# Decoder layer on eight cores: PE turns the second grams (masked) and the first weights, GpSimd takes beta, the last features go ahead of the grams, and first loads, masks and warm matmuls are rearranged

### Which function is being tuned?

```python
# x [16, 128, 128]: 16 steps, 128 sequences, width 128; each core has 16 sequences
def fast_weight_memory(q, k, v, beta):            # 16 heads of 64, 16 steps
    for t in steps:
        delta = beta_t * (v_t - W @ k_t)
        W = W + outer(delta, k_t)
        out_t = W @ q_t
def attn(h):                                      # h = layernorm(x)
    q, k, v, beta = split(h @ w_qkvb.T); beta = sigmoid(beta)
    q, k = elu(q) + 1, elu(k) + 1, each divided by its sum
    key_denom = sum(shifted_cumsum(k) * k); beta *= key_denom; k /= key_denom + eps
    o = SCALE * fast_weight_memory(q, k, v, beta) / (sum(cumsum(k) * q) + eps)
    return layernorm(h + o @ w_o.T)
x = x + attn(layernorm(x))
x = x + cross_attention(layernorm(x), ctx, mask, bias)   # 16 heads of 8, softmax over 128 keys
x = x + bitlinear_ffn(layernorm(x))                      # silu(gate) * up, rows rounded to 8 bits
```

### Which lines change?

Second grams (c = 1): ACT copies them as before, and PE turns them by matmuls with a right side (tri_d) that holds the causal masks, so that they come masked in PSUM; DVE reads them there and neither transposes nor masks. First weights (c = 0): DVE, not GpSimd, spreads them, PE turns them by 64 small matmuls, and ACT copies them to wt. The factor beta, 1 / (1 + e), is made by GpSimd. The last features (unit 7) go ahead of the grams of the second group of sequences. The residual xn is added into PSUM by PE, and the layer norm reads PSUM. Some additions of epsilon move from GpSimd to DVE. Queries are split 1 and 2 heads to ACT, 3 and 2 to DVE. In cross attention the masks of own heads move from DVE into the matrices of gather_heads (four matmuls in place of one), DVE takes the copies of units 3 and 6, an exp waits for its own score tile alone, and the numbers of warm matmuls change. wbeta is loaded second.

```diff
@@ -47,11 +47,14 @@
...
 NEG = -1.0e9
+Q_ACT = (1, 2)
+EPS_DVE = ((0, 0), (0, 1), (2, 1))
+GRAM_ACT = (2, 2, 4, 4)
 CONTEXT = (0, 2, 1, 3)
 ROW_FLOOR = 1e-5 * float(np.sqrt(LN_EPS))
 ROUND = 12582912.0
 WARM = 2
-START_WARM = 10
+START_WARM = 8
...
-    uses += [((kind, n), 2 + 2 * (m % 2) + k) for m, n in enumerate(CONTEXT) for k, kind in enumerate(("xk", "xv"))]
+    for m, n in enumerate(CONTEXT):
+        if m == 3:
+            uses += [(("turned",), 4)]
+        uses += [((kind, n), 2 + 2 * (m % 2) + k) for k, kind in enumerate(("xk", "xv"))]
     uses += [(("wmean",), 0), (("crow",), 0)]
     number, table = {}, {}
...
@@ -305,9 +320,9 @@
         @block.sync
         def _(sp):
             sp.dma_start(xs[:, 0, :], x[0]).then_inc(x_in[0], 16)
+            sp.dma_start(wb_s[:, :], wbeta).then_inc(wb_in, 16)
             sp.dma_start(wqk_s[:, 0:2], wqk[:, 0:2]).then_inc(wqk_in[0], 16)
             sp.dma_start(lay_s[:, :], lay).then_inc(lay_in, 16)
-            sp.dma_start(wb_s[:, :], wbeta).then_inc(wb_in, 16)
             sp.dma_start(wqk_s[:, 2:4], wqk[:, 2:4]).then_inc(wqk_in[1], 16)
             sp.dma_start(wqk_s[:, 4:8], wqk[:, 4:8]).then_inc(wqk_in[2], 16)
...
@@ -400,7 +415,7 @@
             for j in range(TILES):
                 pe.wait_ge(xn_ready, j + 1)
                 produced(nc.tensor.transpose(take(("xT", j))[:, 0:P], xn[:, j, :], id_s[:, :]), ("xT", j))
-                keep_warm(WARM, 4)
+            keep_warm(WARM, 4)
             for j in range(TILES):
                 drained(pe, ("xT", j))
...
@@ -412,8 +427,8 @@
             pe.wait_ge(kq_ones, 1)
             grams(0)
             project_qk(6)
+            project_qk(7)
             grams(1)
-            project_qk(7)
 
             def values(k):
...
+            def turn_second(*pair):
+
+                if pair[0] == 0:
+                    pe.wait_ge(gram_act, NQ + 1)
+                    pe.wait_ge(tri_ready, 1)
+                    pe.wait_ge(lay_in, 16)
+                pe.wait_ge(gram_part, pair[-1] + 1)
+                for s in range(T1):
+                    for k in pair:
+                        q = slice(32 * k, 32 * k + 32)
+                        block = DG[q, 1, s].rearrange("p e b -> p (e b)")
+                        if s < T:
+                            mm = nc.tensor.matmul(ps[q, 2, 2 * T * s:2 * T * s + 2 * T], block, tri_d[q, s, :], start=True, stop=True)
+                        else:
+                            mm = nc.tensor.matmul(p_ghs[q], block, row_b[q, :], start=True, stop=True)
+                mm.then_inc(gh_turned, 1)
+
...
@@ -462,6 +494,8 @@
                 grams(n)
             values(1)
             values(2)
+            turn_second(0, 1)
+            turn_second(2, 3)
             values(3)
             pe.wait_ge(wo_in, 16)
...
             for k in range(PAIRS // 2):
                 project_values(k)
-            pe.wait_ge(gram_act, 2 * NQ)
             pe.wait_ge(gram_dve, NQ)
...
                     drained(pe, ("vo", k, e))
+            for g in range(NG):
+                nc.tensor.matmul(p_att[g], id_s[:, :], xn[:, g, :], start=True, stop=False)
+            keep_warm(3, 1)
+            pe.wait_ge(wf_ready, 1)
+            o = take(("turned",))
+            for t in range(T):
+                for k in range(PC):
+                    q = slice(32 * k, 32 * k + 32)
+                    mm = nc.tensor.matmul(o[q, 2 * B * t:2 * B * t + 2 * B], wf[q, 0, t].rearrange("p f s -> p (f s)"), row_b[q, :],
+                                          start=True, stop=True)
+            produced(mm, ("turned",))
             for c in range(NC):
-                keep_warm((2, 2)[c], 1)
-                pe.wait_ge(wt_ready, c + 1)
+                keep_warm((2, 4)[c], 1)
+                if c == 0:
+                    drained(pe, ("turned",))
+                else:
+                    pe.wait_ge(wt_ready, 1)
                 for g in range(NG):
...
@@ -511,11 +559,9 @@
             for j in range(TILES):
                 pe.wait_ge(x1n_ready, j + 1)
                 nc.tensor.transpose(p_x1T[j], x1n[:, j, :], id_s[:, :]).then_inc(x1T_full, 1)
-                if j == 0:
-                    keep_warm(WARM, 1)
-            for j in range(TILES):
+                keep_warm(1, 1)
                 pe.wait_ge(x1T_ready, j + 1)
-                for n in range(2):
+                for n in ((1, 0), (0, 1))[j]:
                     nc.tensor.matmul(p_q[j][n], xw_s[:, 0, :], x1T[:, P * j:P * j + P], start=True, stop=True).then_inc(xq_full, 1)
             keep_warm(WARM, 1)
...
-                    keep_warm(WARM, 4 + u % 2)
+                    turned(pe, u - 2)
+                    keep_warm(1, 4 + u % 2)
...
                 g = u % GH
-                nc.tensor.matmul(p_oT[32 * g:32 * g + 32], rsel[:, :, :].rearrange("p k b -> p (k b)"),
-                                 om[:, u % 2].rearrange("p i h d -> p (i h d)"), start=True, stop=True).then_inc(oT_full, 1)
+                for h in range(HG):
+                    mm = nc.tensor.matmul(p_oT[32 * g:32 * g + 32].rearrange("p (i h d) -> p h i d", i=CT, h=HG)[:, h],
+                                          rsel_h[:, h].rearrange("p k b -> p (k b)"), om[:, u % 2, :, h, :], start=True, stop=True)
+                mm.then_inc(oT_full, 1)
 
             def begin_cross(j):
 
...
 
             scores(0)
             scores(1)
-            keep_warm(3 * WARM, 7)
+            keep_warm(2 * WARM, 7)
+            turn_probs(0)
             scores(2)
-            turn_probs(0)
             turn_probs(1)
             weigh_values(0)
...
             nc.scalar.activation(wc_s[:, D:D + 1], wc_n[:, 0:1], ACT.Copy, scale=-1.0).then_inc(wc_ready, 1)
             nc.scalar.activation(row_c[:, D:D + 1], wc_n[:, 1:2], ACT.Copy, scale=-1.0).then_inc(row_ready, 1)
             freed(nc.scalar.activation(row_c[:, 0:D], bank(("crow",))[:, 0:D], ACT.Identity, bias=wc_n[:, 1:2]), ("crow",))
+            filled(act, ("turned",))
+            freed(nc.scalar.activation(wt[:, 0].rearrange("p n t -> p t n"), bank(("turned",)).rearrange("p (t n) -> p t n", n=2 * B),
+                                       ACT.Copy), ("turned",))
...
-            for j in range(TILES):
-                act.wait_ge(xq_full, 2 * j + 1)
-                act.wait_ge(qb_ready, 1)
-                for h in range(2):
-                    last = nc.scalar.activation(Qx[:, :, h, G8 * j:G8 * j + G8],
-                                                p_q[j][0].rearrange("p (b t) -> p t b", t=T),
+            act.wait_ge(qb_ready, 1)
+            for j in range(TILES):
+                act.wait_ge(xq_full, (2, 3)[j])
+                for h in range(Q_ACT[j]):
+                    last = nc.scalar.activation(Qx[:, :, h, G8 * j:G8 * j + G8], p_q[j][0].rearrange("p (b t) -> p t b", t=T),
                                                 ACT.Identity, scale=qm[:, h:h + 1], bias=qb[:, h:h + 1])
                 last.then_inc(qx_act, 1)
 
...
                                                 bias=mx[:, u % 2, i:i + 1], scale=-1.0)
                 last.then_inc(p_ready, 1)
 
             def copy_probs(u):
+                if u in PT_DVE:
+                    return
                 act.wait_ge(pt_full, u + 1)
                 if u >= 2:
                     act.wait_ge(pv_full, u - 1)
-                nc.scalar.activation(pt[:, u % 2].rearrange("p i q -> p (i q)"), p_pt[u % 2], ACT.Copy).then_inc(pt_ready, 1)
+                nc.scalar.activation(pt[:, u % 2].rearrange("p i q -> p (i q)"), p_pt[u % 2], ACT.Copy).then_inc(pt_act, 1)
...
                 r = rstd[:, k, j:j + 1]
-                step(nc.gpsimd.tensor_scalar(r, mv[:, k, j, 1:2], LN_EPS, 1.0, ALU.add, ALU.mult))
+                if (k, j) not in EPS_DVE:
+                    step(nc.gpsimd.tensor_scalar(r, mv[:, k, j, 1:2], LN_EPS, 1.0, ALU.add, ALU.mult))
                 nc.gpsimd.tensor_tensor(r, r, half[:, 0:1], ALU.pow).then_inc(rstd_ready, 1)
...
             step(nc.gpsimd.tensor_tensor(qm[:, :], scaled_h[:, 0:HG], scaled_h[:, HG:2 * HG], ALU.add))
+            pool.wait_ge(c_in, 32)
+            nc.gpsimd.tensor_tensor(tri_d[:, :, :], tri_s[:, :, :, :].rearrange("p a t s -> p s (a t)"),
+                                    row_b.unsqueeze(1).broadcast_to([P, T, 2 * T]), ALU.mult).then_inc(tri_ready, 1)
             pool.wait_ge(half_t_ready, 1)
-            nc.gpsimd.tensor_tensor(rsel[:, :, :], rsel_b[:, :].unsqueeze(1).broadcast_to([P, T2, B]),
-                                    half_t[:, :].unsqueeze(2).broadcast_to([P, T2, B]), ALU.mult).then_inc(rsel_ready, 1)
+            step(nc.gpsimd.tensor_tensor(rsel[:, :, :], rsel_b[:, :].unsqueeze(1).broadcast_to([P, T2, B]),
+                                         half_t[:, :].unsqueeze(2).broadcast_to([P, T2, B]), ALU.mult))
+            nc.gpsimd.tensor_tensor(rsel_h[:, :, :, :].rearrange("p h k b -> p h (k b)"),
```

(135 more changed lines are left out.)

### Where does the old version spend its time?

How to read it: one execution, slowest core, us unless ns; L and a number is a source line. 1 busy time by engine, 2 the same in 40 slices (tenths; PEclk the granted TensorE clock), 3 DMA queues, 4 the chain that set the end, 5 groups by cost and what they waited for, 6 DMA issues and landing times.

```text
span 86.4 us, 2960 instructions; the slowest of 8 cores (85.5 to 86.4 us)
## 1 busy us (share of the span) xinstructions
PE 73.4 (85%) x1160; PEld 57.8 (67%) x1160; DVE 61.1 (71%) x267; ACT 56.0 (65%) x137; POOL 17.6 (20%) x57
## 2 busy tenths in 40 slices
PE   5999978998974964799799787998999999898850
PEld 5978644794953853577677777777888886496620
DVE  0330355677999999999958763989588847597950
ACT  2302789889597659986999153489988836615310
POOL 3371015500021000008205710000000006337200
PEclk9999999999999999999999999999999999999998
DMA  1788936999400001122210000000000000000001
GB/s 38 174 207 219 303 116 144 294 328 298 172 12 0 11 0 35 34 32 53 91 74 8 0 0 0 0 11 0 0 0 8 0 0 0 8 0 4 0 15 46
DMA packets 3931, 5.91 MB, mean 68 GB/s; under 512 B 1211, under 2 KB 2766, under 8 KB 3790
## 3 DMA queue, kind: packets, MB, share of 16 engines
q1 hardware_dynamic: 3550, 5.56, 22.3%
q10 hardware_dynamic: 368, 0.16, 0.7%
HBM read 5.45 MB, written 0.28 MB: 66 GB/s over the span
## 4 chain that ended last, share of the span: by engine, by line
PE 46%; DVE 33%; ACT 6%; DMA 5%; issue 4%; POOL 1%; ACTq 0%; DVEq 0%
PE ps L378 11%; PE ps L371 7%; DVE pr_s L1057 6%; PE ps L560 6%; DMA id_s<-in_ident 5%; DVE yt L1066 5%; PE ps L537 4%; PE ps L548 4%; ACT feat L678 3%; PE ps L572 3%; DVE sc L1186 3%; DVE gh L984 3%; PE ps L392 2%; PE ps L498 2%; DVE small L1024 2%
## 5 line engine op out<-in xcount | busy, mean ns | idle before, releaser
L378 PE MATMUL ps<-ones 128*128 128x128 f32 x128 | 20.6, 309 | 1.0 <-DVE ones L954 1.0
L378 PEld LDWEIGHTS ps<-ones 128*128 128x128 f32 x128 | 18.3, 218 | 2.5 <-DVE ones L954 1.0
L780 ACT ACTIVATE pb<-sc,mx 128x128 f32<-128x128 f32 x32 | 10.1, 393 | 2.6 <-DVE mx L1186 2.6
L966 DVE SCALAR_TENSOR_TENSOR KQ<-feat 128x512 f32<-128x512 f32 x8 | 5.5, 693 | 8.1 <-ACT feat L678 8.1
L1186 DVE CUSTOM_DVE_ANT_0 sc<-ps,side_r,mq 128x128 f32<-128x128 f32 x32 | 9.1, 346 | 1.7 <-PE ps L537 1.3
L678 ACT ACTIVATE feat<-ps 128x512 f32<-128x512 f32 x16 | 8.4, 592 | 2.3 <-PE ps L371 2.3
L371 PE MATMUL ps<-xT,wqk_s 128*128 128x256 f32 x32 | 8.5, 398 | 0.8 <-ACT feat L678 0.8
L371 PEld LDWEIGHTS ps<-xT,wqk_s 128*128 128x128 f32 x32 | 5.5, 189 | 2.9 <-ACT feat L678 1.5
L788 ACT ACTIVATE pt<-ps 128x512 f32<-128x512 f32 x8 | 4.8, 596 | 3.2 <-PE ps L548 3.2
L1057 DVE TENSOR_TENSOR pr_s<-yt,gm 128x15 f32<-128x15 f32 (+11 forms) x33 | 6.3, 227 | 0.1
L444 PE MATMUL ps<-ctx_s,xw_s 128*128 128x512 f32 x8 | 4.4, 629 | 1.7 <-issue 1.7
(11 more groups left out here) (164 smaller groups left out, 143.4 us busy)
## 6 DMA issues: line engine op xcount, KB each, us to landing
ctx_s<-in_ctxT SPq DMA_DIRECT2D x1, 1024.0 KB, 9.8
fw_f<-in_fw SPq DMA_DIRECT2D x1, 768.0 KB, 6.7
wqk_s<-in_wqk SPq DMA_DIRECT2D x2, 256.0 KB, 4.5
wqk_s<-in_wqk SPq DMA_DIRECT2D x1, 512.0 KB, 8.3
wv_s<-in_wv SPq DMA_DIRECT2D x1, 512.0 KB, 8.8
wo_s<-in_wo SPq DMA_DIRECT2D x1, 512.0 KB, 5.2
side_r<-side_scratch SPq DMA_DIRECT2D x2, 256.0 KB
tri_s<-in_tri SPq DMA_DIRECT2D x2, 128.0 KB, 6.8
```

The costliest lines, as they stand in the source:

```text
L378: nc.tensor.matmul(ps[:, k, 0:P], ones[:, :], ones[:, :], start=True, stop=True)
L780: last = nc.scalar.activation(pb[:, u % 2, i, :], sc[:, u % 2, i, :], ACT.Exp, bias=mx[:, u % 2, i:i + 1], scale=-1.0)
L966: nc.vector.scalar_tensor_tensor(out=KQ[:, u // PC, :, SLOTS[u % PC]].rearrange("p b a t -> p b (a t)"), in0=ex[:, u % 2, :].rearrange("p ...
```

### How long did it take before?

| | |
|---|---|
| median of 3 runs | 89.83 us (89.67 to 89.91) |
| profiled execution | 88.25 us, its span 86.4 us |
| cores' spans | 85.5 to 86.4 us, granted clock 0.991 to 1.0 |
| PE busy | 73.4 us (85%) |
| PE weight loads busy | 57.8 us (67%) |
| DVE busy | 61.1 us (71%) |
| ACT busy | 56.0 us (65%) |
| POOL busy | 17.6 us (20%) |
| chain that ended last | PE 46%, DVE 33%, ACT 6%, DMA 5%, issue 4% |

### What happened to the run time?

Slower: a run takes 5.9% more time than it did.

The changed kernel takes 94.49 us (median of 4 runs, 94.09 to 96.55) against 89.87 us before: ratio 1.0594, interval [1.0413, 1.0775]. It is slower by 4.6 us, where 3.4 us less were forecast.

A forecast was written before the change was run, and what follows sets the result against it. It took the solve on DVE, PE's queue to the attention output and the cross attention pipeline as successive bounds. Gains of 0.5 + 0.6 + 0.4 + 0.2 + 1.7 = 3.4 us gave 86.4 us, range 84.6 to 88.4.

The forecast's parts named there:

- The limit passes from the vector engine to the matrix engine: Attention output: once the solve is shorter, PE's queue instead of DVE sets it, so it comes only about 0.5 us earlier.
- PE's earlier work moves up by about 1 us: PE's queue before the attention output: about 1 us earlier, because the features of unit 7 and the start come earlier.
- The new tail of the queue: PE after the context: three warm matmuls 0.9 us, 64 turning matmuls 1.2, ACT's copy 0.6, four warm matmuls 1.2.
- stated way to the other side: PE's new tail outruns what moved up, costing 2 us, and cross units keep their pace of 2.0 us: 90.3 us.
- The vector engine's part, 3.5 us shorter: Solve on DVE: transposes, masking, beta and a slowed multiply leave or shrink, so DVE ends some 3.5 us earlier.
- Beta on GpSimd: Solve on DVE: making beta leaves the vector engine's queue, about 0.5 us saved.
- Norms and queries, 1.0 us: Behind the attention output: two residual additions go (0.6 us), first tile's queries start before the second is turned (0.4).
- Cross attention, 1.9 us: Cross attention: one warm pair less at its head (0.2 us); fewer warm matmuls and relieved ACT in steady units (1.7).

### Why was the prediction wrong?

The forecast was 86.4 us, the measured time 94.49. The main cause: work was moved to the matrix engine as small matmuls, and its instruction supply, not its array, was the scarce thing there. 68 matmuls of 32x32x32 put alone into the kernel before, in an idle place and with results unused, made it 2.5% slower (91.76 us; on a core at full clock its span rose by 1.6 us, and six other cores had a lower clock in or behind the gap) though they are 1.3 us of array work. With the three moves (second grams, first weights, beta) undone and all else kept, the changed kernel took 87.63 us, below the 89.73 of the kernel before beside it.

- **The limit passes from the vector engine to the matrix engine.** Right, and the trace has it plainly: the vector engine waits 4.0 to 5.8 us for the output on seven cores. But the size was wrong, and this is the step that failed: the output was forecast 0.5 us earlier and came 4.7 us later (core 1: 48.9 against 44.2 us). The forecast's own terms did not give its 0.5. The context ended at 41.52 us on the core it read; 3.9 us of new work behind that (three warm matmuls 0.9, turning 1.2, copy 0.6, four warm matmuls 1.2), the first weights (1.0) and the half of the second that the first tile needs (0.8) make 47.2, and 1 us earlier is 46.2, where the output stood at 45.04: 1.2 us later.
- **"PE's earlier work moves up by about 1 us."** Wrong, and the largest part of the miss. The second grams and the values did start 0.4 us earlier, but the context started 2.05 us later. The gap of 1.74 us ahead of the context, put down to no releaser, was in the trace before and was passed over in the forecast. Ahead of it 127 records of small matmuls (a record is one pass, and each matmul has two) with their weight loads run in 2.04 us, and the context starts 3.8 us after they began. The 68 matmuls added 136 records and eight warm records went: 128 more, one gap more, of 1.78 us. Without the 68 the context starts at 31.1 to 33.9 us; with them at 35.8 to 38.4. Each such gap follows a count: after 594 records in the kernel before, after 594 and 722 in the changed one, and with eight records added between them still after 722. It also follows a transfer: the queue for instructions brought 11 blocks of 16 KiB in the changed kernel and 9 before, and the matrix engine goes on 1.3 to 1.8 us after one has ended. The Trainium skill, "Runtime: NRT & Kernel Launch", section "Instruction fetch mechanics", says that instructions come in blocks of 16 KiB, 256 of them, and that crossing into a new block is mostly hidden. Size and spacing agree with the trace: 16 KiB each, and 128 matmul and 128 load records from gap to gap. "Mostly hidden" does not hold where small matmuls run back to back: 1.2 to 2.3 us show at both counts on all eight cores. Other waits at these places were over: the copies on the scalar engine that the second block needs had ended 1.0 to 1.6 us before it started (0.1 in the kernel before), and the vector engine's last reading of the masked grams, for which the context now also waits, was over 4 us ahead of the context once beta was made by the vector engine again, while the gap of 1.5 to 2.0 us stayed.
- **The new tail of the queue.** Undersized. From the end of the context to the end of the second weights of the first tile 6.5 us pass, 2.65 more than before: residual and three warm matmuls 1.2, turning 1.2, the scalar engine's strided copy with its waits 1.2 (0.6 was taken; the copy alone is 1.03), and four warm matmuls of 1.1. These are 4.7 us where the forecast had 3.9; it then set them against gains that did not come. Its stated way to the other side, 90.3 us, had the new tail outrunning what moved up, with 2 us for it; with the later context it was 4.7.
- **The vector engine's part, 3.5 us shorter.** Forecast from what left its queue. It ended 0.2 us earlier on core 1 and 1.8 later on core 4, because of the wait for beta; with beta back on the vector engine it ended at 41.0 to 43.2 us on the eight cores, where 43.2 to 44.2 stood before.
- **Beta on GpSimd.** The forecast counted 0.5 us saved and priced the power at nothing. It took 5.45 us for 32 elements per partition, though 0.55 us for one such element stands in the trace before, and the vector engine stood for 2.5 to 4.5 us. It cost next to nothing in this kernel: with beta back on the vector engine the output came at 48.2 to 49.7 us on full-clock cores, where it had come at 48.7 to 49.9. It is the next limit: once the second grams were back on the vector engine, the matrix engine waited 3.1 us for the late solve.
- **Norms and queries, 1.0 us.** Forecast for two additions that go and queries that start earlier. Measured 0.1 us: from the output to the first scores 7.68 us where it was 7.76. The two residual additions did go (0.5 us), but the second tile is turned only after the first tile's projections in the queue, and that gave 0.5 back.
- **Cross attention, 1.9 us.** Forecast for fewer warm matmuls and a relieved scalar engine. Measured 1.3 us from the first scores to the end (32.2 against 33.5 us); a unit takes 1.82 us where it took 2.0. The direction was right, its size somewhat too large.
- **The clock.** Not in the forecast. After gaps of 1.5 and 2.3 us within 6 us, one core in eight ran the context at 0.57 of the clock on mean from 38 to 42 us. Its span of 92.8 us stands 3.7 above the median of 89.1, but it was 1.9 late before its clock fell; 1.7 go with the clock. Since time less the slowest span is 1.8 us in both profiled executions, the slowest core before was near 88.0 us (an estimate); so of the 4.6 us about 3.2 are on the median core and about 1.4 come from a worse slowest core. In the profiled kernels such falls in this stage came in or behind idle time of the matrix engine; that the idle time causes them is not shown, as other cores with the same gaps kept the full clock, and with two of the gaps filled another core fell at a third gap.

What stays open: how the 1.3 to 1.8 us between the end of a transfer and the next matmul arise, and why the first loads came later with the first weights back on the vector engine, in the one execution that was profiled; its context started later for that.

### What carries over to other kernels?

Price small matmuls by their instructions as well as their columns: read in the trace how far apart equal blocks of them start, and look for idle time of the matrix engine that has no releaser. Here such a gap in the kernel before meant that the instruction supply was already spent, and 68 more small matmuls cost more than they stream (1.6 us of span on a core at full clock), even in idle time. Count the records from the first matmul to each gap: a few records more or fewer ahead of it decide whether it falls among small matmuls, where it shows, or among large ones, where it hardly did (0.2 us). When work leaves the engine on the path, follow the queue that takes it to its next hand-over, count the warm matmuls in it, and price a function on its new engine from a row of the same shape.

### What did the runs show of the hardware that was not expected?

- The matrix engine got 256 instructions (128 matmul and 128 load records) per 3.8 us in steady small-matmul stretches on core 1 (3.5 to 4.4 on the eight cores), while it ran them in 2.04 us; with 68 idle-time matmuls a gap of 2.40 us appeared.
- On core 1 these 3.80 us are 1.15 from the matrix engine's going on to the start of the next 16 KiB transfer, 1.10 of transfer, and 1.56 from its end to the next matmul.
- GpSimd's power: 0.55 us for one element per partition, 5.45 us for 32.
- GpSimd products (one of 128x512 in 2.05 us, then smaller ones) overlapped two of the vector engine's feature products, and the two took 1.89 us together where one takes 0.69.
- The granted clock was between 0.50 and 0.80 on mean over some stretches of 4 us, in or behind gaps of 1.5 to 3.1 us, on one core of eight in the changed kernel and on six with the small matmuls alone; other cores with the same gaps kept the full clock.
